# Two-layer conditioned transformer on one core: six loads change places in SyncE's list

## The chip, the cores and the metric

The kernel runs on one core of one Trainium2 chip. The metric is device time in microseconds (us) of one execution, the median of three runs.

## What is computed

The input x is 32 sequences of 32 tokens with 144 features, and cond is one vector of 144 for each sequence. Two transformer blocks follow each other. Everything is float32.

```
mod = silu(cond) @ Wa + ba                      # 6 x 144 numbers for each sequence, and for each layer
sh1, sc1, g1, sh2, sc2, g2 = split(mod, 6)
x = x + g1 * attention(layernorm(x) * (1 + sc1) + sh1)
x = x + g2 * mlp(layernorm(x) * (1 + sc2) + sh2)
```

In the first layer attention is causal over the 32 tokens, with 16 heads of 9 features, and the MLP (144 to 576 to 144) uses silu. In the second layer attention goes over the 16 heads of one token, and the MLP uses gelu. The second layer has its own modulation, from the same cond.

## The kernel before

**Tiles and turns.** The 1024 tokens are 8 tiles of 128 rows (4 sequences each). All engines run a software pipeline of 14 turns written out by hand: in turn i, tile i is at its first layer norm, tile i-1 at causal attention's scores, tile i-2 at the rest of first-layer attention and its MLP's input, and so on up to lag 6. Each engine executes its list strictly in the order written, so a wait holds up everything behind it on that engine.

**Norms.** There are four layer norms (0 and 1 in the first layer, 2 and 3 in the second). VectorE (DVE) takes `statistics` and `variance`, GpSimd (POOL) the inverse root; `centre` (line 600) multiplies by the scale from MOD, `modulate` (line 609) adds the shift, and `gate` (line 617) multiplies the branch's output by the gate.

**The modulation.** MOD holds 12 x 144 numbers for each row of each tile. Tiles 0 and 1 get their first three parts directly: TensorE (PE) multiplies a repeated cond by the weights wa00 (`direct`, line 867), and ScalarE (ACT) copies the result to MOD (line 424). All the rest goes another way. `modulation(i)` on PE (line 878) computes layer i's whole modulation for 32 sequences as 64 rows of 432, from the weights wa[i][0] and wa[i][1]; ACT copies it to `mods[i]` (line 418); SyncE (SP) stores it to `kept[i]` in memory (`keep`, line 249); and `replicate(q, first, last)` (line 257) reads it back in four transfers, spread over the 128 rows, into norm q's part of MOD for tiles first to last-1. `centre` waits for these in the groups of tiles 0, 1, 2-3, 4-7.

**Where modulation(1) stands.** PE runs it at the end of its turn 1, behind the scores of tile 0 (`causal_scores`, lines 935 and 940) and ahead of turn 2, in which come the transpose of tile 1's norm 0 (line 893), its values (907), its queries and keys (923), the transpose of tile 0's probabilities (951), the weighing of values (962), the transpose of the context (970) and the projection (978). Turn 3 then begins with tile 0's norm 1 and its MLP (`hidden`, line 993).

**The end of DVE's turn 1.** Behind `causal_max` and `causal_shift` of tile 0 come `causal_sum_inverse` (line 641, which waits for the weighing in PE's turn 2), `causal_context`, and `halve_w2` (lines 579 and 580), which waits for the load dn0 and scales that weight. After that turn 2 begins with tile 2: statistics and `centre(2, 0)`, which waits for `replicate(0, 2, 4)`.

**SP's list.** All weights and x are loaded by DMAs issued on SP in one hand-written order, and the stores and the replication stand in the same list. An instruction of SP that waits (`keep(0)` waits for ACT's copy of `mods[0]`) holds back every load written after it. The first loads are cond, wa00 (270 KB), x of tile 0, attn0, rest0, x of tile 1 and wa01 (270 KB); those that the change touches are named in the diff: wa10 and wa11 (270 KB each, the second layer's modulation weights), x of tiles 2 to 7 (432 KB), p0 (72 KB), up0 and dn0 (288 and 360 KB, the first layer's MLP weights).

Of the kernel before, what the change touches and what calls it, by code (L numbers as in the profile page):

```python
# [102 lines left out]
def build(nc, src, out):  # L103
    ctx = ExitStack()
    with ctx:
        def sb(name, shape, dt=F32):
            return ctx.enter_context(nc.sbuf_tensor(name, shape, dt))
# [4 lines left out]
        def sem(name):  # L112
            return ctx.enter_context(nc.semaphore(name))
# [27 lines left out]
        w1m = [sb(f"w1m_{i}", [P, MLP]) for i in range(2)]  # L141
# [11 lines left out]
        w2 = [sb(f"w2_{i}", [P, MC, D]) for i in range(2)]  # L153
# [47 lines left out]
        load = {n: sem("load_" + n) for n in (  # L201
            "cond", "kmask", "ident", "wa00", "wa01", "wa10", "wa11", "x0", "x1", "x", "attn0", "rest0", "rest1", "p0", "up0", "dn0", "qkv1",
            "wp1", "up1", "dn1")}
# [42 lines left out]
        def keep(queue, i):  # L246

            queue.wait_ge(S[f"act_mod{i}"], 1)
            queue.dma_start(kept[i], mods[i][:]).then_inc(S[f"kept{i}"], 16)

        def replicate(queue, q, first, last):

            queue.wait_ge(S[f"kept{q // 2}"], 16)
            of = kept[q // 2].rearrange("(h t b) f -> h b t f", h=2, b=SEQS)[q % 2]
            for b in range(SEQS):
                to = MOD[32 * b:32 * b + 32, first:last, 3 * q:3 * q + 3, :].rearrange("r t k f -> r t (k f)")
                queue.dma_start(to, of[b, first:last].unsqueeze(0).broadcast_to([SEQ, last - first, 3 * D])
                                ).then_inc(modded[q][GROUPS.index(first)], 16)
# [15 lines left out]
        @block.sync  # L274
        def _(sp):
            out_t = out.rearrange("b s f -> (b s) f").rearrange("(t p) f -> p t f", p=P)

            def modulation_weights(i, half):

                sp.dma_start(wa[i][half][:].rearrange("p k n -> p (k n)"), src[f"wa{i}{half}"]  # L280
                             ).then_inc(load[f"wa{i}{half}"], 16)

            sp.dma_start(cnd[:].rearrange("p k b -> p (k b)"), src["cond"]).then_inc(load["cond"], 16)
            modulation_weights(0, 0)
            sp.dma_start(X[:, 0, :], src["x"][:, 0, :]).then_inc(load["x0"], 16)
            sp.dma_start(attn0[:], src["attn0"]).then_inc(load["attn0"], 16)
            sp.wait_ge(S["zeros0"], 1)
            sp.dma_start(rest0[0:REST], src["rest0"]).then_inc(load["rest0"], 16)
            sp.dma_start(X[:, 1, :], src["x"][:, 1, :]).then_inc(load["x1"], 16)
            modulation_weights(0, 1)  # L290
            sp.dma_start(X[:, 2:TILES, :], src["x"][:, 2:TILES, :]).then_inc(load["x"], 16)
            sp.dma_start(wp0m[:], src["p0"]).then_inc(load["p0"], 16)
            keep(sp, 0)
            sp.dma_start(w1m[0][:], src["up0"]).then_inc(load["up0"], 16)
            replicate(sp, 1, 0, 1)
            replicate(sp, 0, 2, 4)
            modulation_weights(1, 0)
            modulation_weights(1, 1)
            sp.dma_start(w2[0][:].rearrange("p m n -> p (m n)"), src["dn0"]).then_inc(load["dn0"], 16)
            replicate(sp, 1, 1, 2)  # L300
            sp.dma_start(wqkvm[:], src["qkv1"]).then_inc(load["qkv1"], 16)
            sp.wait_ge(S["zeros1"], 1)
            sp.dma_start(rest1[0:REST], src["rest1"]).then_inc(load["rest1"], 16)
            keep(sp, 1)
            replicate(sp, 1, 2, 4)
            replicate(sp, 2, 0, 1)
            replicate(sp, 0, 4, TILES)
            sp.dma_start(wp1[:].rearrange("p j n -> p (j n)"), src["wp1"]).then_inc(load["wp1"], 16)
            replicate(sp, 2, 1, 2)
            sp.dma_start(w1m[1][:], src["up1"]).then_inc(load["up1"], 16)  # L310
            sp.dma_start(w2[1][:].rearrange("p m n -> p (m n)"), src["dn1"]).then_inc(load["dn1"], 16)
            replicate(sp, 3, 0, 1)
            replicate(sp, 2, 2, 4)
            replicate(sp, 1, 4, TILES)
            replicate(sp, 3, 1, 2)
            replicate(sp, 2, 4, TILES)
            replicate(sp, 3, 2, 4)
            replicate(sp, 3, 4, TILES)

            with sp.Fori(0, TILES) as t:  # L320
                sp.wait_ge(S["dve_x3"], t + 1)
                sp.dma_start(out_t[:, bass.ds(t, 1), :], X[:, bass.ds(t, 1), :]).then_inc(S["out"], 16)
            sp.wait_ge(S["out"], 16 * TILES)
# [790 lines left out]
```

## Time and profile before

| | before |
|---|---|
| median of 3 runs | 239.06 us (238.91 to 241.64) |
| the profiled execution's own time | 239.7 us |
| its span in the trace | 237.9 us |
| busy: PE, DVE, POOL, ACT | 177.5, 158.0, 108.8, 86.7 us |
| mean granted clock of PE | 0.857 |
| moved by DMA | 12.15 MB |

The span is what the trace covers; 1.8 us of the profiled execution lie around it. PE busy is the time with a matmul in the array; PEld is the loading of weights into it. The granted clock is 1 at 2.4 GHz and 0.5 at 1.2 GHz. SPq and ACTq are the DMA-issuing instructions of SyncE and ScalarE. A row of the timeline merges neighbouring instructions of one line: start, length, engine, line, what is written and read, how many.

### The profile page before, as it was taken

What the parts mean: (1) busy time and instruction counts of PE and PEld (TensorE: products, weight loads), DVE (VectorE), ACT (ScalarE), POOL (GpSimd) and SP (SyncE); (2) the same over time, 40 slices, a digit from 0 to 9 for tenths busy, and PEclk for the clock granted to TensorE, in tenths of its full rate; (3) what the DMA queues carried; (4) which work ended last, traced back from release to release, by engine and by line L of the source; (5) the groups of instructions that cost most, each with busy time, mean ns of one, the idle gap of its engine ahead of it and who ended that gap; (6) DMA issues with size and microseconds to landing.
All of it is one profiled execution on the core that took longest, in us unless ns stands there. A gap on an engine that the chain in (4) does not pass through costs nothing.

```text
span 237.9 us, 5477 instructions
## 1 busy us (share of the span) xinstructions
PE 177.5 (75%) x2176; PEld 132.9 (56%) x2176; DVE 158.0 (66%) x398; ACT 86.7 (36%) x195; POOL 108.8 (46%) x183
## 2 busy tenths in 40 slices
PE   7691196796995798897889689799489758547473
PEld 2260055585683496687579458657347634426462
DVE  7412003514768997996997799599979859949301
ACT  2150044135172245196249329525324303403001
POOL 5110000102547935972791596379179338745000
PEclk9997557568898789999999999999999755956959
DMA  6504946999800000000000000000000000000000
GB/s 164 129 3 111 263 120 174 296 226 223 187 5 0 4 0 3 0 4 3 12 3 3 12 3 0 15 4 1 0 15 1 0 15 0 1 12 0 15 0 12
DMA packets 8477, 12.15 MB, mean 51 GB/s; under 512 B 1539, under 2 KB 7171, under 8 KB 8451
## 3 DMA queue, kind: packets, MB, share of 16 engines
q1 hardware_dynamic: 8196, 11.73, 20.1%
q8 instruction: 17, 0.28, 0.5%
q10 hardware_dynamic: 254, 0.07, 0.1%
q14 instruction: 10, 0.07, 0.1%
HBM read 10.98 MB, written 0.81 MB: 50 GB/s over the span
## 4 chain that ended last, share of the span: by engine, by line
PE 45%; DVE 31%; POOL 8%; issue 7%; ACT 3%; DMA 3%; SPq 2%; POOLq 0%; DVEq 0%; ACTq 0%
PE bank_a L923 7%; DVE o L697 5%; DVE xm L609 5%; PE bank_g L1028 5%; PE bank_e L1006 5%; PE bank_b L993 4%; DVE X L624 3%; PE bank_f L993 3%; PE bank_s L907 3%; POOL rstd L359 3%; PE bank_g L1006 3%; PE bank_e L1015 2%; DVE st L587 2%; POOL pa L243 2%; DVE pq L235 2%
## 5 line engine op out<-in xcount | busy, mean ns | idle before, releaser
L357 POOL TENSOR_TENSOR ve<-mv,epst 128x1 f32<-128x1 f32 x32 | 8.5, 266 | 110.5 <-DVE mv L591 110.5
L243 POOL TENSOR_TENSOR pa<-P,QKV 128x288 f32<-128x288 f32 x48 | 39.7, 850 | 2.6 <-ACT P L489 2.6
L235 POOL TENSOR_TENSOR pq<-QKV 128x288 f32<-128x288 f32 x48 | 40.0, 867 | 1.3 <-ACT QKV L485 1.3
L671 DVE TENSOR_REDUCE s<-pq 128x64 f32<-128x576 f32 x32 | 23.3, 728 | 0.8 <-POOL pq L235 0.7
L697 DVE TENSOR_REDUCE o<-pa 128x36 f32<-128x576 f32 x32 | 22.7, 727 | 0.0
L1028 PE MATMUL bank_g<-wp,y 32*32 32x144 f32 (+1 forms) x320 | 13.8, 323 | 11.2 <-DVE X L624 11.2
L609 DVE SCALAR_TENSOR_TENSOR xm<-u,rstd,MOD 128x144 f32<-128x144 f32 x32 | 19.6, 621 | 3.7 <-POOL rstd L359 3.2
L359 POOL TENSOR_TENSOR rstd<-ve,mhalf 128x1 f32<-128x1 f32 x32 | 18.5, 577 | 2.5
L617 DVE TENSOR_TENSOR bank_g<-bank_g,MOD 128x144 f32<-128x144 f32 x16 | 4.9, 309 | 22.0 <-PE bank_g L1028 11.9
L1028 PEld LDWEIGHTS bank_g<-wp,y 32*32 32x32 f32 (+1 forms) x320 | 10.3, 120 | 13.3 <-DVE X L624 12.5
L600 DVE SCALAR_TENSOR_TENSOR u<-X,mv,MOD 128x144 f32<-128x144 f32 x32 | 11.9, 379 | 8.2 <-ACT MOD L424 7.6
L993 PE MATMUL bank_b<-xmT,w1m 128*128 128x128 f32 x64 | 15.0, 321 | 2.4 <-ACT xmT L432 2.2
L993 PE MATMUL bank_f<-xmT,w1m 128*128 128x128 f32 x64 | 15.3, 326 | 1.9 <-ACT xmT L432 1.9
L641 DVE RECIPROCAL rs<-bank_c 128x16 f32<-128x16 f32 x8 | 2.0, 249 | 19.3 <-PE bank_c L962 19.3
L923 PE MATMUL bank_a<-xmT,attn 128*100 128x128 f32 x64 | 14.5, 312 | 0.0
L993 PE MATMUL bank_b<-xmT,rest 128*128 128x128 f32 x64 | 14.4, 312 | 0.0
L993 PE MATMUL bank_f<-xmT,rest 128*128 128x128 f32 x64 | 14.0, 306 | 0.0
L432 ACT ACTIVATE xmT<-bank_f 128x256 f32<-128x256 f32 x8 | 3.1, 384 | 29.8 <-PE bank_f L893 29.8
L993 PEld LDWEIGHTS bank_f<-xmT,w1m 128*128 128x128 f32 x64 | 11.6, 226 | 4.1 <-ACT xmT L432 3.3
L993 PEld LDWEIGHTS bank_b<-xmT,w1m 128*128 128x128 f32 x64 | 11.3, 221 | 4.4 <-ACT xmT L432 3.9
L1006 PE MATMUL bank_e<-w,hT 128*128 128x144 f32 (+1 forms) x80 | 12.4, 307 | 1.7 <-DVE hT L654 1.7
L1006 PE MATMUL bank_g<-w,hT 128*128 128x144 f32 (+1 forms) x80 | 11.6, 292 | 2.5 <-ACT hT L495 2.5
(130 smaller groups left out, 424.5 us busy)
## 6 DMA issues: line engine op xcount, KB each, us to landing
MOD<-kept SPq DMA_DIRECT2D x16, 216.0 KB, 6.5
MOD<-kept SPq DMA_DIRECT2D x16, 108.0 KB, 4.0
MOD<-kept SPq DMA_DIRECT2D x24, 54.0 KB, 4.4
wa<-in_wa SPq DMA_DIRECT2D x4, 270.0 KB, 3.7
w<-in_dn SPq DMA_DIRECT2D x2, 360.0 KB, 5.0
w1m<-in_up SPq DMA_DIRECT2D x2, 288.0 KB, 3.8
out<-X SPq DMA_DIRECT2D x8, 72.0 KB, 1.6
X<-in_x SPq DMA_DIRECT2D x1, 432.0 KB, 6.0
```

Of the source, the lines that this page charges most:

```text
L235: return engine.tensor_tensor(pq[:, hs], q.unsqueeze(2).broadcast_to([P, n, H, HD]), k.unsqueeze(1).broadcast_to([P, n, H, HD]), ALU.mult)
L243: return engine.tensor_tensor(pa[:, hs], p.unsqueeze(2).broadcast_to([P, n, HD, H]), v.unsqueeze(1).broadcast_to([P, n, HD, H]), ALU.mult)
L357: nc.gpsimd.tensor_tensor(ve[i][:], mv[i][:, 1:2], epst[:], ALU.add).then_inc(S[f"pool_ve{i}"], 1)
L359: nc.gpsimd.tensor_tensor(rstd[i][:], ve[i][:], mhalf[:], ALU.pow).then_inc(S[f"rstd{i}"], 1)
L600: nc.vector.scalar_tensor_tensor(u[i][:], tile(X, t), mv[i][:, 0:1], mod(t, 3 * i + 1), ALU.subtract, ALU.mult).then_inc(S[f"cen{i}"], 1)
L609: nc.vector.scalar_tensor_tensor(xm[i][:, 0:D], u[i][:], rstd[i][:], mod(t, 3 * i), ALU.mult, ALU.add).then_inc(S[f"xm{i}"], 1)
L671: nc.vector.tensor_reduce(s1[:, hs], pq[:, hs], axis=AX.X, op=ALU.add).then_inc(S["dve_s1"], 1)
L697: nc.vector.tensor_reduce(o1[:, hs], pa[:, hs], axis=AX.X, op=ALU.add).then_inc(S["dve_o1"], 1)
L923: last = mm(bank_a[0:HI + GW, col:col + P], wqk[k][:, which, j, :], xmT[0][:, k, :], start=k == 0, stop=k == KC - 1)
L993: last = mm(dst, w1[i][k][:, m * P:m * P + cols], xmT[xi][:, k, :], start=k == 0, stop=k == KC - 1)
L1006: last = mm(dst, hT[i][0:r, m, :], w2[i][0:r, m, :], start=m == 0, stop=m == MC - 1)
L1028: last = mm(bank_g[32 * s:32 * s + 32, 0:D], y2[32 * s:32 * s + rows, j, 0:SEQ], wp1[32 * s:32 * s + rows, j, :], start=j == 0, stop=j == 4)
```

## The change

In SP's list four loads move. The second layer's modulation weights (wa10, wa11) go from behind `replicate(0, 2, 4)` to right behind wa01, ahead of x of tiles 2 to 7 and p0. The first layer's MLP weights, up0 and dn0, go ahead of `keep(0)`: up0 stood right behind it, dn0 behind wa11. The number of instructions, the bytes, every wait and the lists of all other engines stay as they are.

```diff
             modulation_weights(0, 1)
+            modulation_weights(1, 0)
+            modulation_weights(1, 1)
             sp.dma_start(X[:, 2:TILES, :], src["x"][:, 2:TILES, :]).then_inc(load["x"], 16)
             sp.dma_start(wp0m[:], src["p0"]).then_inc(load["p0"], 16)
+            sp.dma_start(w1m[0][:], src["up0"]).then_inc(load["up0"], 16)
+            sp.dma_start(w2[0][:].rearrange("p m n -> p (m n)"), src["dn0"]).then_inc(load["dn0"], 16)
             keep(sp, 0)
-            sp.dma_start(w1m[0][:], src["up0"]).then_inc(load["up0"], 16)
             replicate(sp, 1, 0, 1)
             replicate(sp, 0, 2, 4)
-            modulation_weights(1, 0)
-            modulation_weights(1, 1)
-            sp.dma_start(w2[0][:].rearrange("p m n -> p (m n)"), src["dn0"]).then_inc(load["dn0"], 16)
             replicate(sp, 1, 1, 2)
```

## Rows read from the trace of the kernel before

**Rows 1.** The page's 40 slices of 5.95 us: PE's granted clock, DMA rate.

```profile
PEclk9997557568898789999999999999999755956959
GB/s 164 129 3 111 263 120 174 296 226 223 187 5 0 4 0 3 0 4 3 12 3 3 12 3 0 15 4 1 0 15 1 0 15 0 1 12 0 15 0 12
```

**Rows 2.** Waits: who waited for whom, us in total, times, longest.

```profile
DVE rs L641 <- PE bank_c L962: 19.3, 1, 19.3
...
PE bank_e L878 <- DMA wa<-in_wa: 10.1, 1, 10.1
```

**Rows 3.** The chain that ended last, 0 to 80 us: start, us, what.

```profile
16.29 1.60 PE bank_b L878 x8
...
18.45 2.20 DMA kept<-mods
...
24.78 3.98 DMA wa<-in_wa
...
28.89 3.09 PE bank_e L878 x8
31.99 0.63 PE bank_a L893 x2
...
33.17 1.19 PE bank_s L907 x64
34.36 3.54 PE bank_a L923 x16
...
41.24 1.31 PE bank_c L978 x4
...
46.47 3.75 PE bank_b L993 x16
...
51.27 0.72 PE bank_s L907 x56
52.00 1.92 PE bank_a L923 x16
...
63.18 0.38 PE bank_b L893 x2
...
64.02 2.05 PE bank_b L993 x16
```

**Rows 4.** Timeline of SP's DMA issues, 0 to 60 us.

```profile
4.45 0.43 SPq L292 DMA_DIRECT2D wp0m<-in_p  x1
...
20.68 3.59 SPq L257 DMA_DIRECT2D MOD<-kept  x8
24.31 0.89 SPq L280 DMA_DIRECT2D wa<-in_wa  x2
25.25 0.43 SPq L299 DMA_DIRECT2D w<-in_dn  x1
25.72 1.82 SPq L257 DMA_DIRECT2D MOD<-kept  x4
...
33.07 6.73 SPq L257 DMA_DIRECT2D MOD<-kept  x12
```

**Rows 5.** Timeline of PE and of DVE, 16 to 60 us.

```profile
18.11 0.67 PE L940 MATMUL bank_s<-Kx,qT 36*32 36x128 f32 x32
...
40.10 0.45 DVE L579 TENSOR_SCALAR w<-w 128x576 f32<-128x576 f32 x1
...
41.22 0.37 DVE L600 SCALAR_TENSOR_TENSOR u<-X,mv,MOD 128x144 f32<-128x144 f32 x1
...
57.03 0.37 DVE L600 SCALAR_TENSOR_TENSOR u<-X,mv,MOD 128x144 f32<-128x144 f32 x1
```

**Rows 6.** DMA issues in 3.99:4.4, 23.9:24.2 and 25.2:25.6 us: KB, us to landing.

```profile
X<-in_x SPq DMA_DIRECT2D x1, 432.0 KB, 6.0
...
MOD<-kept SPq DMA_DIRECT2D x1, 108.0 KB, 2.6
...
w<-in_dn SPq DMA_DIRECT2D x1, 360.0 KB, 4.8
```

## The prediction

> **What bounds the kernel now.** I read the slices of the page first. DMA moves 164 and 129 GB/s in the first two slices and 3 GB/s in the third (11.9 to 17.9 us): the queue is empty there, though nine weights are still to come [rows 1]. PE's clock drops in the same region, to 0.5 in the fifth and sixth slices (23.8 to 35.7 us) [rows 1]. Over the whole span PE is busy 75% and DVE 66%, so a later stage is no place for a large change by loads; the hole in the first 30 us is. The waits then name it: PE waited 10.1 us, once, for the load of wa, at line 878, which is `modulation(1)`; and DVE's largest single wait, 19.3 us for the weighing of values at line 962, stands behind it on PE [rows 2]. The two are one hole seen from two engines and are not added.
>
> The chain of waits says why the load is late. PE finishes `modulation(0)` at 17.89; ACT copies it, SP stores it at 18.45 and the store takes 2.20; only then come eight replicating transfers, issued from 20.68 in 3.59 us, and behind them the two wa loads at 24.31 and 24.78; the second lands 3.98 later, at 28.76, and PE starts line 878 at 28.89 [rows 3, 4]. So wa10 and wa11 were not slow to move: they were not asked for until a store that has nothing to do with them had landed. The last load ahead of the store was issued at 4.45 [rows 4]; SP then sat still for 13.6 us.
>
> **The loads moved early.** Nothing is added or taken away in number: every issue on SP keeps its 0.43 or so. wa10 and wa11 go out at 3.98 and 4.45, x behind them at about 4.9, p0 at 5.4, up0 5.9, dn0 6.3 (steps of 0.47, from p0's place [rows 4]). Ahead of the store lie 540 + 288 + 360 = 1188 KB more than before. When do they land? Before, x, issued at 3.98, landed 6.0 later, at about 10.0 [rows 6], and the first two slices moved (164 + 129) x 5.95 = 1740 KB [rows 1]. The further 1188 KB take 1188/240 = 5 us at a rate between the later busy slices (223 to 296) or 1188/147 = 8.1 us at the mean of the first two, so the queue is empty between 15 and 18.3 us. Ahead of wa11 stand 1.13 MB and wa10, less than what had landed by 10.0 before, so it lands by about 12 at the latest. PE wants it at 18.78, the end of the scores (18.11 + 0.67) [rows 5]. The wait goes whole, with some 6 us to spare.
>
> Loads ahead of wa10 keep their places, so turn 0 and turn 1 up to 18.78 stay. x of tiles 2 to 7 and p0 land up to some 4 us later than before, at about 14; their readers come after 26. The cover is wide, and without it each microsecond would cost one.
>
> **Term 1, the wait.** PE starts `modulation(1)` at about 18.85 and no longer at 28.89: 10.04 us, the 10.1 of the wait [rows 2, 3, 5].
>
> **Term 2, the clock.** The same eight matmuls took 1.60 us for layer 0, at the full clock (2.4 GHz), and 3.09 for layer 1, at half (1.2 GHz), after PE had stood idle from 18.78 to 28.89 [rows 3]. With the hole gone PE passes from the scores straight to line 878 and the idle time that stood ahead of the fall is not there. What ran at half speed behind it and could run at full speed: `modulation(1)` 3.09 to 1.60, the transposes of line 893 0.63 to 0.38, the values of line 907 1.19 to 0.72, queries and keys of line 923 3.54 to 1.92; the second numbers are the same groups later in the chain [rows 3]. That is 1.49 + 0.25 + 0.47 + 1.62 = 3.83 us, all in a row on the chain. The trace doesn't show this stretch at full clock, so the term has two ends: 0 (the clock falls as before, the gaps for ACT's copies being enough) and 3.83. I take 3.8, because PE is then busy nearly without a gap from the full-clock group at 16.29 to 24, and the clock was up (9 tenths) in the slice of 11.9 to 17.9 and went down only in the one in which the hole begins [rows 1]. From the projection on (41.24) PE waits for ACT and DVE between short groups and I expect the same half clock as before: line 993 takes 3.75 us there and 2.05 a turn later [rows 3]. If that too came out fast, 1.7 us more would go there and near 1 us in the groups around it: the low end.
>
> The Trainium skill (TensorE: Matmul & The Clock Gate, Part 1) says that the throttled clock is the default and that activity releases it; by that rule term 2 is real as far as PE stays busy, and the row pair 3.09 against 1.60 agrees.
>
> **What is late next.** Four things could take the hole's place. (a) dn0: `halve_w2` stands in DVE's list at 40.10 and would come at about 26.2; dn0 was issued at 25.25 and landed 4.8 later, at 30.05 [rows 4 to 6]. Left where it was, it would have held DVE and given back about 4 us; it moves too, lands before 18.3, and costs nothing. up0 likewise, needed at 46.47 before. (b) `replicate(0, 2, 4)`: its last transfer was issued near 23.84 and landed 2.6 later, at 26.4 [rows 6]. `centre(2, 0)` read it at 41.22 [rows 5]; 13.9 earlier is 27.3. The store and these eight issues keep their times. The margin shrinks from 14.8 us to 0.9. I cost it at nothing; each microsecond beyond it would cost at most one. (c) The later replication. SP's list behind the eight issues is shorter by the loads taken out, so (1, 1, 2) is issued at 24.31 where it was 25.72, and `keep(1)`, which had waited for PE until 32.57, goes as soon as SP gets there, at about 27.1; all replication behind it comes 5.5 us earlier, while its readers come 13.9 earlier. The first reader of that batch, `centre(0, 2)`, was at 57.03 [rows 5] and moves to 43.1; its batch of twelve was issued by 39.80 [rows 4], and with 4 us to land and 5.5 taken off is there by 38.3. Margin 5 us. The later groups are read a turn or more apart (15 us and over), and the last are issued within 25 us. (d) The store itself: it would queue behind loads still in flight at 18.45. By the two rates the queue empties at 15 to 18.3, so nothing; at 129 GB/s, the slower of the two slices [rows 1], at 19.4, and the store lands up to 1 us late, most of it inside the margin of (b).
>
> The Trainium skill (DMA: Bandwidth & Descriptors, Queues, rings and completion order) speaks against putting loads ahead of a store: a semaphore's increment lands only after every earlier write from the same DMA engine. By it, the store at 18.45 pays for whatever is still moving; the sum stays as it is while the queue is empty by then, which the third slice's 3 GB/s makes room for, and no row of before shows the store behind a load.
>
> **The sum.** 10.04 + 3.83 - 0 = 13.9 us. From about 80 us on all engines run their lists paced by each other and not by a transfer, so the shift is handed on to the end unchanged. The profiled execution took 239.7 us (span 237.9 and 1.8 around it): 239.7 - 13.9 = 225.8. The median of the runs is 0.64 lower: 225.2. I write 225.3.
>
> **The rivals.** *Clock stays low*: the wait goes but the fall comes anyway, at or soon after 20.5. Then 10.0 to 11.5 us go (with only line 878 fast), time 227.5 to 229.0. For it: the gap of some 0.6 us behind the transposes, and that 33.2 to 37.9 ran at half speed though PE was busy. Against: that stretch came from a low clock, not from a high one. *Clock stays high longer*, into the projection and line 993: 225.2 - 2.7 = 222.5. For it: PE comes to that stretch without an idle time before it; against: groups of half a microsecond with gaps as long. *The replication takes the wait's place*: (b) is tight at 0.9 us. If each landing comes 3 to 8 us later because the loads are in the way, 2 to 7 us come back and the time is 227 to 232. The slices and the issue times speak against it. *The other side, slower than before*: the store waits behind the 1188 KB. `centre(2, 0)` follows the store's landing (20.65) by the eight issues and one landing, 5.8 us, so the gain is gone when the store lands 13.9 + 0.9 = 14.8 us late, at 35.4, and each further microsecond costs one. That asks for a rate of 1188/(35.4 - 2.2 - 10) = 51 GB/s (2.2 for the store, 10 where the old loads end), four tenths of the slower of the first two slices; at 45 GB/s the time would be some 3 us over before, 242. *The change doesn't do what it says*: x's load behind wa10 and wa11 could starve turn 2 instead; it has 12 us of margin, so this is no case of its own.
>
> **How the numbers follow.** Forecast 0.58; clock low 0.20; clock high longer 0.10; replication late 0.08; slower 0.02; the rest is scatter. Of the three runs of before one lay 2.6 us above the others, so a time 2 us off on either side is nothing strange. The range reaches from the high-clock case to the low-clock one with that scatter on it: 222.0 to 230.0. Within 2%, which is about what a measurement of this kernel can tell from no change, means above 234.3 here: only a replication nearly all late or a store late by ten microseconds leads there, 0.04; slower 0.02; faster 0.94.
>
> **What would show it.** In the changed kernel's waits the row of line 878 for wa is gone and DVE's 19.3 at line 641 is near 5 to 6. Line 878's second group starts near 18.9 and lasts 1.6 (if 3.1, term 2 failed); line 923's second group takes 1.9. The store still goes out at 18.45 and lands in 2.2. `centre(2, 0)` stands near 27.3 with no idle time that ends with a transfer; `halve_w2` near 26.2. The fourth and fifth slices of the clock rise above 0.7 and 0.5. It would be wrong if a new wait of several microseconds stood at line 600 or 579, or if the first matmuls of line 907 (10.90) came later because the early loads had slowed attn0 and rest0.

## The result and the profile after

The changed kernel takes 224.18 us (221.43 to 226.0) and the kernel before, beside it, 239.84: a ratio of 0.930 with a 95% interval of 0.919 to 0.941. Timed a second time, on another occasion and in more runs, it took 224.21 against 238.33, 0.937 (0.932 to 0.943). The forecast was 225.3 us, 222.0 to 230.0. The profiled execution took 226.0 us with a span of 224.2, so the two traces lie 13.7 us apart; the sum made against the trace of before said 13.9. It is the longest of the changed kernel's four executions, 2% above the fastest; the ratio of 0.930 leaves it out, and what is read from its trace below is set beside a faster execution (experiment 5) where it matters.

In the slices (5.6 us each now) PE's clock is at full through the first five, to 28 us, where it had been at half from 23.8 us on [rows 1]; and DMA's third slice, 3 GB/s before, now moves 135:

```profile
PEclk9999956979976999999999999999999557857859
GB/s 169 227 135 38 135 206 251 282 232 229 113 1 3 3 0 3 1 16 0 3 3 13 3 3 0 15 4 0 16 1 0 0 16 0 13 1 0 16 0 13
```

The waits no longer hold a row of PE for the load of wa [rows 2], and DVE's 19.3 us have become 5.4:

```profile
DVE rs L641 <- PE bank_c L962: 5.4, 1, 5.4
```

The chain answers to [rows 3] line by line. The second group of line 878 follows the scores at once and runs at full clock, 1.60 us; so do lines 907 and 923. No DMA stands in it any more:

```profile
16.22 1.57 PE bank_b L878 x8
...
18.11 0.60 PE bank_s L940 x32
18.71 1.60 PE bank_e L878 x8
...
21.27 0.76 PE bank_s L907 x57
22.03 1.92 PE bank_a L923 x16
...
27.29 1.23 PE bank_c L978 x4
...
32.44 3.75 PE bank_b L993 x16
...
50.26 2.05 PE bank_b L993 x16
```

Subtract the starts to see where the time went: 28.89 to 18.71 is 10.2 us already at line 878, 41.24 to 27.29 is 13.95 at the projection, 46.47 to 32.44 is 14.0, 64.02 to 50.26 is 13.8, and at the end 13.7 remain. All of the gain is made before 27 us, and hardly anything of it is lost in the 197 us behind.

SyncE's list [rows 4]. The store is still issued at 18.39, and the first replication begins 2.2 us later; `keep(1)` now waits for nothing but its place:

```profile
3.50 1.36 SPq L280 DMA_DIRECT2D wa<-in_wa  x3
...
5.85 0.56 SPq L295 DMA_DIRECT2D w1m<-in_up  x1
6.46 0.50 SPq L296 DMA_DIRECT2D w<-in_dn  x1
18.39 0.51 SPq L249 DMA_DIRECT2D kept<-mods  x1
20.60 6.70 SPq L257 DMA_DIRECT2D MOD<-kept  x12
...
28.28 0.45 SPq L249 DMA_DIRECT2D kept<-mods  x1
```

The group of twelve is not evenly spaced. Its sixth issue took 1.65 us where the others took 0.34 to 0.43, and so the eighth, the last transfer of tiles 2 and 3, went out at 25.01 and not at 23.84 as before. Both rows, each read by itself:

```profile
22.84 1.65 SPq L257 DMA_DIRECT2D MOD<-kept  x1
...
25.01 0.43 SPq L257 DMA_DIRECT2D MOD<-kept  x1
```

On DVE [rows 5], `halve_w2` stands at 26.15 without a wait, and one new, small wait has come: 0.39 us at `centre(2, 0)`, whose releaser is the replication of tiles 2 and 3. Behind it DVE still waits 0.61 us for PE's projection, so little of the 0.39 is on the path.

```profile
26.15 0.45 DVE L579 TENSOR_SCALAR w<-w 128x576 f32<-128x576 f32 x1
...
27.56 0.37 DVE L600 SCALAR_TENSOR_TENSOR u<-X,mv,MOD 128x144 f32<-128x144 f32 x1 [0.39 <-DMA MOD<-kept]
28.55 0.32 DVE L617 TENSOR_TENSOR bank_c<-bank_c,MOD 128x144 f32<-128x144 f32 x1 [0.61 <-PE bank_c L978]
```

Landings of the loads issued early and of the last transfer of tiles 2 and 3 (issues near 3.99, 6.46 and 25.01 us; the last column is us from issue to landing), to set against [rows 6]:

```profile
wa<-in_wa SPq DMA_DIRECT2D x1, 270.0 KB, 6.4
...
w<-in_dn SPq DMA_DIRECT2D x1, 360.0 KB, 7.6
...
MOD<-kept SPq DMA_DIRECT2D x1, 108.0 KB, 2.5
```

The last early load is there at 6.46 + 7.6 = 14.1 us. The DMA rate in the stretches of 9 to 14 us says the same (start and end, length, busy time of PE, PEld, DVE, ACT, POOL, then clock, DMA share, GB/s):

```profile
9.00:11.00 2.00, 0.89 (x19) 0.54 (x22) 1.38 (x7) 0.38 (x1) 0.00 (x0) 1.00 0.99 237
11.00:13.00 2.00, 2.00 (x69) 1.92 (x61) 1.12 (x3) 0.88 (x4) 0.69 (x2) 1.00 1.01 376
13.00:14.00 1.00, 1.00 (x8) 1.00 (x7) 0.00 (x0) 0.28 (x1) 0.05 (x1) 1.00 0.23 80
```

### The profile page after: what moved, and what is told of

Read it like the earlier page. It is cut to its first block, busy times and chain, and to the rows that moved or that the text cites. A ratio compares the mean times of both kernels' runs of the same rounds, so it can differ in the third digit from the quotient of the medians.

```text
span 224.2 us, 5477 instructions
## 1 busy us (share of the span) xinstructions
PE 174.1 (78%) x2176; PEld 130.7 (58%) x2176; DVE 158.0 (70%) x398; ACT 86.5 (39%) x195; POOL 108.7 (48%) x183
## 4 chain that ended last, share of the span: by engine, by line
PE 47%; DVE 33%; POOL 8%; issue 7%; ACT 3%; POOLq 0%; DVEq 0%; ACTq 0%
PE bank_a L923 7%; DVE o L697 6%; DVE xm L609 6%; PE bank_g L1028 6%; PE bank_e L1006 5%; PE bank_b L993 4%; DVE X L624 3%; PE bank_f L993 3%; PE bank_g L1006 3%; POOL rstd L359 3%; PE bank_s L907 3%; PE bank_e L1015 3%; DVE st L587 2%; POOL pa L243 2%; DVE pq L235 2%
## 5 line engine op out<-in xcount | busy, mean ns | idle before, releaser
L1028 PE MATMUL bank_g<-wp,y 32*32 32x144 f32 (+1 forms) x320 | 13.8, 323 | 11.1 <-DVE X L624 11.1
L1028 PEld LDWEIGHTS bank_g<-wp,y 32*32 32x32 f32 (+1 forms) x320 | 10.2, 119 | 13.2 <-DVE X L624 12.4
L923 PE MATMUL bank_a<-xmT,attn 128*100 128x128 f32 x64 | 13.4, 293 | 0.0
L923 PE MATMUL bank_a<-xmT,rest 128*100 128x128 f32 x64 | 12.7, 281 | 0.0
```

Of the source, the lines that this page charges most:

```text
L923: last = mm(bank_a[0:HI + GW, col:col + P], wqk[k][:, which, j, :], xmT[0][:, k, :], start=k == 0, stop=k == KC - 1)
L1028: last = mm(bank_g[32 * s:32 * s + 32, 0:D], y2[32 * s:32 * s + rows, j, 0:SEQ], wp1[32 * s:32 * s + rows, j, :], start=j == 0, stop=j == 4)
```

## The experiments

My theory: the gain is one wait of PE (10 us) and the clock that the wait had brought down (3.8 us), and up0 and dn0 only keep a second wait from taking its place. Three questions were open: whether the clock's part is real, whether the MLP's loads matter, and how near the store is to paying for the loads ahead of it. In the diffs a plus or a minus is against the kernel named.

### 1 and 6. Only the modulation weights move

Against the changed kernel:

```diff
-            sp.dma_start(w1m[0][:], src["up0"]).then_inc(load["up0"], 16)
-            sp.dma_start(w2[0][:]..., src["dn0"]).then_inc(load["dn0"], 16)
             keep(sp, 0)
+            sp.dma_start(w1m[0][:], src["up0"]).then_inc(load["up0"], 16)
             replicate(sp, 1, 0, 1)
             replicate(sp, 0, 2, 4)
+            sp.dma_start(w2[0][:]..., src["dn0"]).then_inc(load["dn0"], 16)
```

> Only wa10 and wa11 move; up0 and dn0 stay where they were before. My theory: the wait of 10.1 us for wa goes and the clock stays at full through line 923, but dn0 is now issued only behind the first eight replicating transfers, at about 24.3 us, and lands near 29 us, so the halving of the weight on VectorE, which stood at 26.2 in the changed kernel, waits to about 29: some 2.5 to 3 us of the 13.7 come back, time about 3 us over the changed kernel's. Rival: the first-layer MLP's loads are a passenger (their readers have slack) and the time is that of the changed kernel.

Measured: 223.81 us against 239.12, 0.935 (0.930 to 0.940). The median is that of the changed kernel in another session; the trace has the wait.

```profile
16.43 1.60 PE bank_b L878 x8
...
25.17 3.74 DMA w<-in_dn
28.93 0.46 DVE w L579
...
34.23 3.75 PE bank_b L993 x16
```

dn0 is on the chain and holds DVE for 2.49 us. Line 993 starts at 34.23, where the changed kernel's trace has 32.44. Part of these 1.8 us lies ahead of the wait: from the start of the first group of line 878 to that of line 993 are 17.8 us here and 16.2 in the changed kernel, so the wait costs 1.6, about half of the 3 us that I had expected. A median that says nothing and a trace that shows a wait on the chain called for a second timing beside the changed kernel.

> Only wa10 and wa11 moved, as in the first experiment, now timed beside the changed kernel. Theory: the wait of 2.5 us for dn0 at line 579 is on the path and costs 1.8 us (its one trace, against that of the changed kernel). Rival: the earlier medians (223.8 and 224.2) are right and it costs nothing, because something later absorbs it.

> The changed kernel itself, as the measure for the three beside it. Expected: 223 to 225 us. In its trace the 0.4 us in which VectorE waited at line 600 for the replication of tiles 2 and 3 should be there again, between 0 and 0.6 us.

Measured in one session: 225.45 us (0.947, 0.942 to 0.952) for the modulation weights alone, 224.21 (0.937, 0.932 to 0.943) for the whole change. That is 1.2 us between the medians and 2.2 by the ratios, with intervals that touch. The wait was there again, 2.84 us:

```profile
28.21 0.46 DVE L579 TENSOR_SCALAR w<-w 128x576 f32<-128x576 f32 x1 [2.84 <-DMA w<-in_dn]
```

In this pair of traces the stretch from line 878's first group to line 993 takes 18.1 us with the wait and 16.2 without: 1.9. But the loss doesn't last. With the wait, the clock was up again for the next groups of lines 893, 978 and 1015 (0.41, 0.49 and 1.69 us, where the changed kernel took 0.66, 0.96 and 2.37), and by the end of line 1015, near 47 us, the two traces are level; their spans are 222.7 and 222.6. In experiment 1 those groups were slow in both traces and the 1.6 us stayed. So the wait and its 1.6 to 1.9 us on the chain ahead of line 993 are shown; what is left of them at the end differs from execution to execution, and where the clock comes back is the difference that these traces show.

In the changed kernel's second trace the 0.4 us at line 600 was not there: it comes and goes with the execution.

### 10. Only the MLP's loads move

Against the kernel before:

```diff
+            sp.dma_start(w1m[0][:], src["up0"]).then_inc(load["up0"], 16)
+            sp.dma_start(w2[0][:]..., src["dn0"]).then_inc(load["dn0"], 16)
             keep(sp, 0)
-            sp.dma_start(w1m[0][:], src["up0"]).then_inc(load["up0"], 16)
...
-            sp.dma_start(w2[0][:]..., src["dn0"]).then_inc(load["dn0"], 16)
```

> Only up0 and dn0 move ahead of the store; wa10 and wa11 stay where they were before. Theory: they hide nothing by themselves, since their readers stand behind PE's wait for wa; that load and the wait stay as before and the time is that of before (239), within 0.5 us. Rival: they give a part of the 13.7 us by themselves.

Measured: 238.75 us against 239.18, 0.999 (0.996 to 1.003). Nothing, and PE's wait is as it was:

```profile
PE bank_e L878 <- DMA wa<-in_wa: 10.6, 1, 10.6
```

So the four loads are not four gains. (The title counts six: x and p0 only change places with them.) wa10 and wa11 make the gain; moving dn0 saves 1 to 2 us of it, and up0 and dn0 are worth nothing alone.

### 2. The modulation weights right behind the store

Against the changed kernel:

```diff
-            modulation_weights(1, 0)
-            modulation_weights(1, 1)
             sp.dma_start(X[:, 2:TILES, :], ...)
...
             keep(sp, 0)
+            modulation_weights(1, 0)
+            modulation_weights(1, 1)
```

> As the changed kernel, but wa10 and wa11 are issued right behind the store of the modulation (about 18.9 and 19.4 us), ahead of its replication, which goes out two issues later at most. PE would wait from 18.7 to about 23.3. If the gain is the wait and the clock (my theory), the wait alone costs 4.6 us and the clock, which falls in the hole, costs the further 3.5 to 3.8: about 8 us over the changed kernel, with line 878's second group at 3.1 us. If only the wait counts, 4.6 us over it, with that group at 1.6.

Measured: 232.92 us against 239.12, 0.975 (0.969 to 0.980), 8.7 us over the changed kernel's time. PE waited 4.9 us for wa, and the chain reads:

```profile
18.98 0.58 SPq L280
19.61 3.87 DMA wa<-in_wa
23.61 3.10 PE bank_e L878 x8
...
27.89 1.19 PE bank_s L907 x64
29.08 2.89 PE bank_a L923 x16
...
39.97 3.75 PE bank_b L993 x16
```

With half the hole, line 878 is back at 3.10 us and line 907 at 1.19; line 923 is between the two (2.89), for the clock comes back within it. From trace to trace line 993 is 39.97 - 32.44 = 7.5 us later: 4.9 us of wait and 1.5 + 0.4 + 1.0 for these three lines, with 0.3 more for line 893 and 0.5 less for the projection. So half the hole brought back half the wait but 2.7 of the 3.8 us of the clock's part: the clock fell in the shorter hole too, but it was up again sooner within line 923 and stayed up through the projection (0.74 us). (The medians, of two sessions, differ by 8.7 us, 1.2 more than this stretch.)

### 3. The kernel before, with PE kept busy in the hole

```diff
                 if i == 1:
+                    for _k in range(46):
+                        mm(bank_g[:], warm[:, 0:P], warm[:], start=True, stop=True)
                     modulation(1)
```

> The kernel before with its load order unchanged and 46 matmuls of 512 columns on zeros, written to a bank that is free then, in PE's list ahead of modulation(1): they take some 9.8 us at full clock and fill the hole in which PE waited for wa. The wait's term stays, only the clock's is given: my theory expects line 878's second group at 28.9 us to take 1.6 us and not 3.1, line 923 1.9 and not 3.5, and the whole kernel to be 3.8 us faster than before, about 235.5. Rival: the clock falls anyway, no gain (or a small loss if the filling runs over the wait).

Measured: 234.40 us against 239.12, 0.983 (0.976 to 0.989). The loads are as late as ever; what is different is the clock:

```profile
22.77 4.37 DMA wa<-in_wa
27.28 1.66 PE bank_e L878 x8
...
30.66 1.92 PE bank_a L923 x16
...
41.15 3.75 PE bank_b L993 x16
```

From the start of line 878 to that of line 993 are 13.87 us here and 46.47 - 28.89 = 17.58 before [rows 3]: 3.7 us, where the prediction's second term was 3.83. The whole trace is 5.4 us shorter; the other 1.6 lie ahead of all this, in the first matmuls (below). This is the direct measurement of the clock's term, without a change to any load. The medians differ by 4.7 us, of which a part is those first matmuls.

### 4. The changed kernel, with PE kept busy in turn 2

```diff
+            def busy(n, bank=bank_g):
+                for _k in range(n):
+                    mm(bank[:, 0:256], warm[:, 0:P], warm[:, 0:256], start=True, stop=True)
...
                     transpose_norm(t, 0)
+                    if i == 2:
+                        busy(4)
...
```

The same stands behind `transpose_probs` (5), `weigh_values` (5), `transpose_context` (4) and `causal_scores` (9).

> The changed kernel with 27 matmuls of 256 columns on zeros put into the gaps of PE's turn 2 (4, 5, 5, 4 and 9 of them, 0.11 us each at full clock), where PE waits for ScalarE and VectorE. In the changed kernel the clock falls at 27.3 us and comes back at 37.5. If the fall comes from those gaps, it is put off: the projection takes 0.7 us and not 1.2, line 993 2.05 and not 3.75, together 2.5 to 3 us less than the changed kernel, about 221.5. Rival: the gaps were not its cause, or the fall comes later at a place as dear: 0 to 1 us.

Measured: 221.79 us against 239.12, 0.926 (0.921 to 0.932), with 224.2 for the changed kernel in the other sessions. The projection takes 0.74 us and line 993 (997 here) 2.02:

```profile
27.04 0.74 PE bank_c L982 x4
...
31.45 2.02 PE bank_b L997 x16
```

From line 878's start to the end of that group are 15.0 us, against 17.5 in the changed kernel: 2.5 us. With the gaps filled the clock did not fall, so in the changed kernel it was these gaps, of 0.56 to 0.72 us, that brought it down. They don't fix the place: in experiment 2 the same gaps stood ahead of the projection, which still took 0.74 us, and the clock fell only behind it.

### 7. Tiles 2 and 3 first

```diff
-            replicate(sp, 1, 0, 1)
             replicate(sp, 0, 2, 4)
+            replicate(sp, 1, 0, 1)
```

> The changed kernel with the first two replications exchanged: norm 0 of tiles 2 and 3 ahead of norm 1 of tile 0. The first then lands some 1.5 us or more earlier, the second about 27 us, still ahead of its reader at 29.9. Theory: the 0.4 us wait at line 600 goes, and at most 0.4 us of the time, since PE's projection ended only at 28.5: 0 to 0.4 us. Rival: nothing can be measured.

Measured: 223.49 us against 238.33, 0.936 (0.931 to 0.941), in the session in which the changed kernel took 224.21. DVE didn't wait at line 600, as in the changed kernel's own trace of that session. No difference can be told.

### 8 and 9. More loads ahead of the store

```diff
             sp.dma_start(w2[0][:]..., src["dn0"]).then_inc(load["dn0"], 16)
+            sp.wait_ge(S["pe_direct"], 2)      # in 9 only
+            sp.dma_start(wqkvm[:], src["qkv1"]).then_inc(load["qkv1"], 16)
+            sp.dma_start(wp1[:]..., src["wp1"]).then_inc(load["wp1"], 16)
+            sp.dma_start(w1m[1][:], src["up1"]).then_inc(load["up1"], 16)
+            sp.dma_start(w2[1][:]..., src["dn1"]).then_inc(load["dn1"], 16)
             keep(sp, 0)
```

The same four loads are taken out at their later places.

> The changed kernel with qkv1, wp1, up1 and dn1 (1224 KB) ahead of the store too, 2412 KB more than in the kernel before. At the 291 GB/s at which the 1188 KB landed the queue empties 4.2 us later, at 18.3 us, just as the store is issued. Theory: the store lands 0 to 1 us later, the replication behind it finds an emptier queue, and the time stays within 0.5 us. Rival, by the rule that a store's completion waits for every write ahead of it: the store lands several microseconds late and centre at line 600 waits for tiles 2 and 3, up to 3 us slower.

Measured: 223.06 us against 238.33, 0.933 (0.928 to 0.939); the changed kernel in that session 224.21, so no difference that can be told. The queue emptied sooner than I had reckoned, at 16 us:

```profile
14.00:15.00 1.00, 1.00 (x9) 0.83 (x8) 0.00 (x0) 0.21 (x1) 0.00 (x0) 1.00 1.05 398
15.00:16.00 1.00, 1.00 (x4) 0.34 (x2) 0.00 (x0) 1.00 (x4) 0.00 (x0) 1.00 0.73 274
```

The store found an empty queue and landed in 2.2 us. (`centre(2, 0)` waited 0.70 us all the same: an issue of the replication had taken 1.95 us, as one took 1.65 in the changed kernel.) That says nothing about a store behind traffic, so the ninth run held the same four loads back until 16.0 us.

> The changed kernel with qkv1, wp1, up1 and dn1 (1224 KB) ahead of the store, but held by one more wait on SyncE until PE has done the direct modulation of tile 1 (about 16.2 us), so that they are still moving when the store goes out near 18.4. This is the mechanism of the slower rival in small. If a store waits for what is ahead of it: at 291 GB/s the loads need 4.2 us from about 17, the store lands near 22 and not 20.6, centre at line 600 waits some 2 us for tiles 2 and 3, and the kernel is 1 to 2 us slower than the changed one. If it doesn't wait: store to landing 2.2 us and no change.

Measured: 223.68 us against 239.18, 0.938 (0.933 to 0.944). The store was issued at 18.14, the last of the loads at 17.32 with 4.3 us to its landing, at 21.6. The store took 3.8 us and not 2.2, and `centre(2, 0)` (line 601 here) waited 1.99 us:

```profile
17.32 0.43 SPq L301 DMA_DIRECT2D w<-in_dn  x1
18.14 0.51 SPq L249 DMA_DIRECT2D kept<-mods  x1
21.92 6.55 SPq L257 DMA_DIRECT2D MOD<-kept  x12
```

```profile
28.92 0.37 DVE L601 SCALAR_TENSOR_TENSOR u<-X,mv,MOD 128x144 f32<-128x144 f32 x1 [1.99 <-DMA MOD<-kept]
```

So the store does pay for what is ahead of it: it landed at 21.9, 0.3 us behind the last load. That is the mechanism of the slower rival. On the chain it cost 0.9 us: from line 878's first group, at 15.97, to line 993, at 33.09, are 17.1 us against 16.2 in the changed kernel. In the kernel's time it didn't show, since line 993 and the two groups behind it then took 4.4 us and not 5.7, with the clock up again within line 993 (3.16 us, not 3.75). The medians of the two sessions differ by half a microsecond in the other direction, less than they can tell.

### 11. Turn 2 and the tail

The seventh and the fourth together, and the same kind of filling (3 to 20 matmuls in a place, into a bank that is free by then) in PE's gaps of turns 10 to 13.

> The changed kernel with the first two replications exchanged, the 27 small matmuls on zeros in turn 2, and more of them (5 to 20 in a place, 256 columns) in PE's gaps of turns 10 to 13, where the clock was at half for 27 us of the changed kernel's last 50. Theory: gaps of PE at half clock are worth time where PE is on the chain: 2.5 us in turn 2 and up to 6 at the end, some 217 us. Rival: at the end DVE and GpSimd hold the chain, or the filling runs over its gaps, and only turn 2's part is left: 221 us.

Measured: 214.90 us against 239.18, 0.899 (0.893 to 0.905): 9 us less than the changed kernel, 2 us less than expected, and the fastest of all. From the fourteenth slice on the clock is at full to the end, and the same groups of the tail take 1.47 and 2.05 us that took 2.67 and 3.78 in the changed kernel:

```profile
PEclk9769999979985999999999999999999999999998
...
189.60 1.47 PE bank_g L1032 x40
...
206.08 2.05 PE bank_f L997 x16
```

```profile
194.96 2.67 PE bank_g L1028 x40
...
214.45 3.78 PE bank_f L993 x16
```

The two spans differ by 10.2 us. Of these 7.6 lie in the tail: from the last group of line 1028 that is fast in both (at 158.95 in the changed kernel, at 156.39 here) to the end are 65.3 and 57.6 us. The tail was filled in many places at once, so which of them matter was not tried.

## Why the prediction was right, and where its terms were off

**Term 1, the wait.** Forecast 10.04 us, read 28.89 - 18.71 = 10.2, of which 0.1 is an earlier start of the whole trace. Undoing half of it (experiment 2) brought back 4.9 us of wait.

**Term 2, the clock.** Forecast 3.83 us out of the two ends 0 and 3.83. The trace after has the four groups at the full-clock values, and experiment 3, which gives only this term, measured 3.7. The clock fell at the projection as expected, and line 993 took 3.75 us again. Here the choice between the ends decided 3.8 us of the forecast, and nothing in the trace of before proved it; it rested on what PE did ahead of the fall. The page TensorE: Matmul & The Clock Gate (Part 1) of the Trainium skill, by which activity releases the throttle, goes with both traces.

**dn0.** Forecast: left in place it would hold DVE until it lands at 30.05 and give back about 4 us. Measured: a wait of 2.5 to 2.8 us, and 1.6 and 1.9 us behind it in the two pairs of traces. The mechanism was right and the size off by two. I had taken the landing time from a queue in which dn0 stood behind wa10 and wa11; without them it was issued as late (25.17, against 25.25) but landed in 3.7 us, not 4.8, and 1 us of the rest was slack that DVE had ahead of the projection.

**The replication of tiles 2 and 3.** This step missed. The forecast had its landing at 26.4 with a margin of 0.9 us and no wait ended by a transfer. What failed is its premise that the eight issues keep their times. The landing was as forecast (2.5 us, where 2.6 had been read), but one issue, the sixth, took 1.65 us and not 0.43, so the last one went out at 25.01 and not at 23.84, landed at 27.5, and `centre(2, 0)` waited 0.39 us. The twelve issues took 6.70 us, where the same eight and four had taken 3.59 + 1.82 = 5.41 [rows 4], and `keep(1)` went out at 28.28, 1.2 us later than forecast, for the same reason. One such issue, of 1.1 to 1.95 us, stands in this batch in every trace with wa10 and wa11 ahead of x of tiles 2 to 7, that of experiment 5 among them, and in none of the four without (before, experiments 2, 3 and 10). What stretches it was not tried and stays open. It cost little because DVE waits for PE right behind it: even the 1.99 us of experiment 9 cost 0.9 on the chain and couldn't be told in the time.

**When the queue is empty.** Forecast 15 to 18.3 us; measured 14.1. The rates of 147 to 240 GB/s that I took from the slices were those of a queue that isn't always full; from 11 to 13 us it moved 376, and 398 in experiment 8. The error was on the safe side.

**The slower rival.** Its premise is shown (experiment 9): a store issued into moving loads lands with them, 1.6 us late behind 1224 KB. The rule that I had set against the change, from DMA: Bandwidth & Descriptors (Queues, rings and completion order) in the Trainium skill, agrees with this. What kept it from deciding is that the queue was idle for 4 us before the store. The point from which it would cost 14 us is far from all that was tried.

**The gain handed on.** Forecast: unchanged behind 80 us. Read: 13.8 at 50 us and 13.7 at the end. And *clock stays high longer* was a case of its own at 222.5; experiment 4 made it so by hand and took 221.8.

## What to carry to other kernels

In a list that one queue works through in order, an instruction that waits is a gate for everything written behind it. Look for the slice in which DMA is idle while loads are still to come, and put ahead of the gate what nothing in it depends on; then look for the next reader in each list behind the removed wait, since a load that had landed 10 us ahead of its reader (dn0) was late once PE was on time. And price an idle stretch of PE twice, once for the wait and once for what runs at half clock behind it: here 10 us of wait cost 14, 4.9 us cost 7.5 in the trace, and filling with idle matmuls was worth 3.7 us in the trace before the change (the hole alone) and 9 us of time after it (turn 2 and the tail).

## What the runs showed that was not expected

The first matmuls of the kernel (line 867, four of them at 4.6 to 5.1 us) take anything from 1.7 to 3.2 us, from execution to execution, with the same instructions ahead of them. From the timelines of the kernel before, of the changed kernel's second trace (its first has 3.22 too) and of experiment 4:

```profile
4.87 3.22 PE L867 MATMUL bank_g<-wa,cX 80*128 80x432 f32 x4
```

```profile
4.69 2.00 PE L867 MATMUL bank_g<-wa,cX 80*128 80x432 f32 x4
```

```profile
4.71 1.69 PE L867 MATMUL bank_g<-wa,cX 80*128 80x432 f32 x4
```

This is on the chain, and it accounts for 1.2 of the 1.6 us by which the changed kernel's two spans (224.2 and 222.6) differ. A second part of the scatter is where the clock comes back: line 993 took 3.75 us in both traces of the changed kernel and 3.04 in experiments 7 and 8, which fill no gap. I therefore take the medians of two kernels here to be good to about 1 us, an estimate from these two sizes; smaller differences were read from the traces, between points behind line 867. In the kernel before, lines 907 and 923 ran at half clock from 33.2 us nearly to 37.9 (its last two matmuls were already faster), although PE was busy nearly throughout [rows 3]; after a fall the clock did not come back as soon as there was work, which is why a hole costs more than its own length.
